# Four-layer graph network on one core: for the last 28 node tiles, a matrix of edge weights built beside the edge stage replaces the gathered rows of the attention pass

**Trace summary.** The page is one execution under the profiler, slowest core; times in us unless marked ns, Lnnn a source line. Parts: engine busy times, 40 slices in busy tenths (PEclk is TensorE's granted clock), DMA queues, the critical chain, the costliest instruction groups (busy, mean ns, idle before and its releaser), DMA issues.

```text
span 7535.1 us, 162540 instructions
## 1 busy us (share of the span) xinstructions
PE 5135.2 (68%) x62923; PEld 4645.7 (62%) x62923; DVE 2909.4 (39%) x5206; ACT 1256.8 (17%) x1584; POOL 3567.2 (47%) x3558
## 2 busy tenths in 40 slices
PE   7999999984444444444466346666656666999999
PEld 6999979982222222222255236566656656999999
DVE  7999941121111111111188534444444443211111
ACT  4777730000000000000066100000000000000000
POOL 2111100007777777777775477777777773000000
PEclk9999999996666666666699667777777777999999
DMA  4444438874333333333376124334334444899898
GB/s 144 181 183 183 183 133 272 279 221 114 91 97 93 95 97 91 97 94 94 90 240 194 45 50 107 105 96 113 106 95 113 105 104 121 267 292 288 289 299 271
DMA packets 559751, 1154.83 MB, mean 153 GB/s; under 512 B 155246, under 2 KB 367216, under 8 KB 546464
## 3 DMA queue, kind: packets, MB, share of 16 engines
q1 hardware_dynamic: 234592, 791.28, 32.7%
q10 hardware_dynamic: 215808, 242.43, 9.9%
q0 software_dynamic: 108896, 114.33, 8.0%
HBM read 898.83 MB, written 248.88 MB: 152 GB/s over the span
## 4 chain that ended last, share of the span: by engine, by line
POOL 37%; PE 30%; issue 19%; DVE 8%; ACT 2%; DMA 2%; DVEq 1%; POOLq 0%; SPq 0%; ACTq 0%; PEldq 0%
POOL gath L389 37%; PE banks L916 21%; DVE area L791 2%; PE banks L844 2%; PE banks L1020 2%; DVE gath L792 1%; DMA gath<-tab_l,idx 1%; PE banks L830 1%; DVE area L2026 1%; DVE gath L794 1%; ACT gath L1482 1%; DVE oneh L792 1%; ACT banks L1479 1%; PE banks L1010 1%; PE banks L1557 1%
## 5 line engine op out<-in xcount | busy, mean ns | idle before, releaser
L389 POOL DMA_INDIRECT gath<-tab_l,idx x3328 | 3143.3, 945 | 1724.9 <-issue 1716.1
L1656 PE MATMUL banks<-area,ones 128*128 128x448 f32 (+1 forms) x1040 | 675.2, 822 | 1202.7 <-DVE area L1968 1201.8
L1020 PE MATMUL banks<-oneh,gath 128*64 128x128 f32 x3328 | 682.8, 398 | 840.7 <-DMA gath<-tab_l,idx 800.2
L1656 PEld LDWEIGHTS banks<-area,ones 128*128 128x128 f32 x1040 | 307.7, 311 | 1528.9 <-issue 1528.3
L1020 PEld LDWEIGHTS banks<-oneh,gath 128*64 128x64 f32 x3328 | 645.6, 216 | 863.1 <-DMA gath<-tab_l,idx 822.2
L1968 DVE TENSOR_TENSOR area<-gath,banks 128x448 f32<-128x448 f32 (+1 forms) x256 | 138.9, 584 | 1658.8 <-DMA gath<-tab_l,idx 1646.4
L880 ACT CAST wide<-banks 128x784 uint16<-128x784 f32 x784 | 651.4, 859 | 228.3 <-PE banks L830 228.3
L844 PE MATMUL banks<-feat,wide 128*128 128x129 f16 x9604 | 671.4, 220 | 0.3 <-ACT wide L880 0.3
L844 PEld LDWEIGHTS banks<-feat,wide 128*128 128x128 fp8e4 x9604 | 606.6, 97 | 0.8 <-issue 0.5
L916 PE MATMUL banks<-wide,gath 128*128 128x128 f16 x9604 | 556.6, 220 | 4.9 <-DVE wide L690 2.6
L1093 DVE TENSOR_SCALAR oneh<-banks,group_w 128x128 f32<-128x128 f32 x1664 | 542.5, 405 | 33.6 <-DVE group_w L1089 33.1
(11 more groups left out here) (277 smaller groups left out, 6394.6 us busy)
## 6 DMA issues: line engine op xcount, KB each, us to landing
gath<-counts SPq DMA_DIRECT2D x294, 784.0 KB, 4.6
oneh<-counts SPq DMA_DIRECT2D x294, 784.0 KB, 4.6
counts<-wide SPq DMA_DIRECT2D x98, 1568.0 KB, 5.2
gath<-counts ACTq DMA_DIRECT2D x98, 784.0 KB, 4.8
area<-counts ACTq DMA_DIRECT2D x98, 784.0 KB, 4.9
area<-edge_feat SPq DMA_DIRECT2D x128, 448.0 KB, 4.3
gath<-tab_l,idx POOLq DMA_INDIRECT x3328
edge_h<-area ACTq DMA_DIRECT2D x128, 416.0 KB, 5.1
```

What stands on the lines that cost most here:

```text
L389: pool.indirect_dma_start(out=to[:, h, c, 0:H], out_offset=None, in_=table[:, :], in_offset=bass.IndirectOffsetOnAxis(ap=idx[:, slot, c:c ...
L1020: last = T.matmul(window[h][0:H, :], near[:, h, c, :], oneh[:, h, c, :], start=(c == 0), stop=(c == C - 1))
L1656: ins = T.matmul(bank[n][:, 0:(hi - lo) * H], ones[:, :], src[:, lo:hi, :].rearrange("p c f -> p (c f)"), start=first and lo == 0, stop=la ...
```

**Starting point.**

| stretch, us | PE | DVE | ACT | POOL | clock | DMA share | GB/s |
|---|---|---|---|---|---|---|---|
| counts, layer 0, 0 to 1680 | 1572.57 | 1027.48 | 772.12 | 163.39 | 0.99 | 0.57 | 199 |
| edge stage, 1680 to 3755 | 866.98 | 401.26 | 113.87 | 1568.44 | 0.66 | 0.37 | 96 |
| messages, rows of layer 2, 3755 to 4245 | 286.37 | 378.37 | 290.75 | 274.42 | 0.90 | 0.61 | 181 |
| attention pass, 4245 to 6310 | 1244.68 | 887.85 | 55.56 | 1560.97 | 0.77 | 0.38 | 97 |
| last block, hops, 6310 to 7535 | 1164.60 | 214.39 | 24.47 | 0.00 | 0.97 | 0.86 | 272 |

**Task.**

```python
# layer 1 (edge stage, then messages)
msg = _mlp(concat([x[row], edge_attr]), W1, b1, g1, be1)   # batch norm over all edges, SiLU
agg = segment_sum(msg, col) / max(cnt, 1)
x = layernorm(x + _mlp(concat([x, agg]), W2, b2, g2, be2))
# layer 2 (attention pass)
h = x @ weight + h_bias
x = layernorm(x + segment_sum(h[src] * attention, dst))
# layer 3: three hops of segment_sum(norm * h[src], dst), then h @ W + b; layernorm(x + ...)
```

**Modification.** For the last 28 tiles (4 of the 14 blocks) a matrix is built that holds, for every source node and every destination of those tiles, the summed attention weights, in two float16 halves. Beside 112 of the 128 groups of the edge stage, 8 entries each are made: VectorE writes one-hots of 32 entries' sources and destinations, TensorE multiplies them into 128 x 392 sums, ScalarE keeps the float16 high part, VectorE subtracts it from PSUM for the low part, and both go to DRAM (1.6 MB a group). The attention pass then gathers 93 groups instead of 128; beside the first 84 of them it loads the matrix in 196 chunks of 0.9 MB and multiplies each by 28 products. The last 28 tiles' blocks finish among the others, in a new order, with a turn every six groups instead of nine. The loops of both passes are written out. The edges' spans are gathered by GpSimd ahead of the edge stage, the attention weights are turned and stored beside the first dense block, and the residual of layer 2 goes through DRAM.

```diff
+MB, MT0 = 10, 10 * TB
+MT = NT - MT0
+GA = 93
+FIRST_U = 12
+NU = 4 * MT
+KEYS = 4 * NT
+CHUNKS = NT // ND_PAIR
+NC = MT * CHUNKS
+TURNS = ((0, 12), (1, 21), (10, 27), (2, 33), (3, 39), (11, 45), (4, 51), (5, 57), (12, 63), (6, 69), (7, 75), (8, 84),
+         (13, 88), (9, GA))
...
+            def entry_onehots(dve, u):
...
+                if u >= 2:
+                    dve.wait_ge(m_mm, 8 * (u - 1))
+                V.tensor_tensor(eq_m, numbers(P), field(0, P), ALU.is_equal).then_inc(m_eq, 1)
+                V.tensor_tensor(pair_m[v], numbers(KEYS), field(1, KEYS), ALU.is_equal)
+                dve.wait_ge(m_eq, u + 1)
+                V.tensor_tensor(low_m[v][0], eq_m, field(2, P), ALU.mult)
+                V.tensor_tensor(low_m[v][1], eq_m, field(3, P), ALU.mult).then_inc(m_oh, 1)
+
+            def low_of_entries(dve, n):
+                dve.wait_ge(m_hi, n + 1)
+                j, v = n % 8, n // 8 % 2
+                V.tensor_tensor(slab_m[v][1][:, :, 4 * j:4 * j + 4],
+                                bank[(5, 7)[n % 2]][:, 0:KEYS].rearrange("p (s d) -> p s d", d=D),
+                                slab_m[v][0][:, :, 4 * j:4 * j + 4], ALU.subtract).then_inc(m_lo, 1)
+
+            def edge_pass_dve(dve):
+                for q in range(GROUPS):
+                    h, i, u = q % 2, q // 2, q - FIRST_U
...
+                    last.then_inc(s_eh, 1)
...
+                    if 0 <= u - 1 < NU:
+                        for n in range(8 * u - 8, 8 * u):
+                            low_of_entries(dve, n)
+                    if 0 <= u < NU:
+                        if u % 16 == 0:
+                            entry_fields(dve, u // 16)
+                        if u % 4 == 0:
+                            dve.wait_ge(m_fld, u // 4 + 1)
+                        entry_onehots(dve, u)
...
+            def high_of_entries(act, n):
+                act.wait_ge(m_mm, n + 1)
+                j = n % 8
+                S.copy(slab_m[n // 8 % 2][0][:, :, 4 * j:4 * j + 4],
+                       bank[(5, 7)[n % 2]][:, 0:KEYS].rearrange("p (s d) -> p s d", d=D)).then_inc(m_hi, 1)
...
+            def entries_of(pe, n):
+                v, j, to = n // 8 % 2, n % 8, bank[(5, 7)[n % 2]][:, 0:KEYS]
+                if n >= 2:
+                    pe.wait_ge(m_lo, n - 1)
+                T.matmul(to, low_m[v][0][:, j, :], pair_m[v][:, j, :], start=True, stop=False)
+                T.matmul(to, low_m[v][1][:, j, :], pair_m[v][:, j, :], start=False, stop=True).then_inc(m_mm, 1)
+
+            def edge_pass_pe(pe, add_up):
...
+                    if 0 <= u < NU:
+                        pe.wait_ge(m_oh, u + 1)
+                        for n in range(8 * u, 8 * u + 8, 2):
+                            for k in range(2):
+                                entries_of(pe, n + k)
+                                next(beside, None)
+                    for _ in beside:
+                        pass
+                    pe.wait_ge(s_eh, q + RING + 1)
+                    add_up(0, ebuf[:, q % 2, :, :], False, False)
+                    pe.wait_ge(s_esq, q + 1)
+                    add_up(1, emsg[:, q % 2, :, :], False, False).then_inc(s_eacc[1], 1)
+                    if 0 <= q - FIRST_U < NU and (q - FIRST_U) % 4 == 0:
+                        fields_by_edge(pe, (q - FIRST_U) // 4)
...
+        def chunks_at(q):
+            return range(7 * q // 3, 7 * (q + 1) // 3) if q < 3 * MT else range(0)
...
+        def matrix_product(pe, n):
+            t, c = divmod(n, CHUNKS)
+            pe.wait_ge(m_in[n % 2], 16 * (n // 2 + 1))
+            if c == 0 and t > 0:
+                pe.wait_ge(m_ev, t)
+            entries = chunk_in[n % 2].rearrange("p (a k s d) -> p a k s d", a=2, k=4, d=BT)
+            for s in range(ND_PAIR):
+                for a in range(2):
+                    last = T.matmul(bank[4][:, 0:P].rearrange("p (k d) -> p k d", d=BT),
+                                    table_m[:, c * ND_PAIR + s, :, :].rearrange("p a f -> p (a f)"), entries[:, a, :, s, :],
+                                    start=(c == s == a == 0), stop=(c == CHUNKS - 1 and s == ND_PAIR - 1 and a == 1))
+            last.then_inc(m_done, 1)
...
+        def att_pass_pe(pe):
...
+            for q in range(GA):
+                att_group(pe, q)
+                for n in chunks_at(q):
+                    matrix_product(pe, n)
+                for n, j in parts_at(q):
+                    part_product(pe, n, j, turned)
+                    issued += 1
+                for n, st in steps_at(q):
+                    steps_pe(pe, n, st, issued)
+                    turned = L2_STEPS * n + (4 if st == 0 else 18)
...
+        def att_pass_sp(sp):
...
+                for n in chunks_at(q):
+                    if n + 2 < NC:
+                        sp.wait_ge(m_done, n + 1)
+                        matrix_in(sp, n + 2)
...
+            with pool.Fori(0, GA // RING) as j:
+                for slot in range(RING):
+                    one(None, slot % 2, slot, 16 * (first * (ITERS // 2) + j + 1), RING * j + slot + 3)
```

More of the change, by code:

```diff
@@ new lines, in gnn_program @@
+        x2_in = nod[:, 0, 1, :, :]
+        free_m = ([kept[:, k * P:(k + 1) * P] for k in range(4)] +
+                  [nod[:, 0, a, 2 * k:2 * k + 2, :].rearrange("p t f -> p (t f)") for a in (0, 2) for k in range(3)] +
+                  [wide[:, NP - (k + 1) * P:NP - k * P] for k in range(3)] + [wide[:, NP - GROUPS * C - P:NP - GROUPS * C]])
+        assert len(free_m) == 2 * TB and GROUPS * C - GA * C >= 3 * P
+        FEAT_D = MT0 * P + W
+        CW = ND_PAIR * P
+        chunk_in = [feat[:, FEAT_D + v * CW:FEAT_D + (v + 1) * CW].bitcast(f16) for v in range(2)]
@@ L210, in gnn_program @@
+        assert FEAT_D + 2 * CW == NP + W and 2 * BN >= GA * C
         near = flat_of(gath)[:, 0:2 * C * H].rearrange("p (s c f) -> p s c f", s=2, f=H)
@@ L961, in gnn_program, with steps_at, parts_at, groups_of @@
         L2_STEPS = 18
[L962 to L972, removed]
+        def steps_at(q):
+            return [(n, st) for n, (_, at) in enumerate(TURNS) for st in range(2) if at + st == q]
+        def parts_at(q):
+            out = []
+            for n, (_, at) in enumerate(TURNS[:-1]):
+                room = min(6, TURNS[n + 1][1] - at)
+                first = at + 2
+                room = room if TURNS[n + 1][1] - at >= 6 else 4 if n + 2 < len(TURNS) else 3
+                out += [(n, j) for j in range(NB) if first + j * room // NB == q]
+            return out
+        def groups_of(n):
+            b = TURNS[n][0]
+            return GA if b == MB - 1 else BEFORE + EACH * b
+        def l2_step(eng, n, step, work=None):
+            eng.wait_ge(l_turn, L2_STEPS * n + step)
+            if work is None:
+                eng.sem_inc(l_turn, 1)
+            else:
+                work(TURNS[n][0], 1).then_inc(l_turn, 1)
+        def part_load(act, i):
+            act.wait_ge(c_mm, i + 1)
+            b, j = TURNS[i // NB][0], i % NB
+            act.dma_start(part_in[j % 2], counts[j * TB:(j + 1) * TB, :, b * BW:(b + 1) * BW]
                           .rearrange("t p n -> p t n")).then_inc(c_in[j % 2], 16)
@@ L982, in keep_block @@
         def keep_block(k):
[L983 to L989, removed]
+            return lambda b, h: S.copy(parts[0][:, b * TB:(b + 1) * TB, :, :], block_rows[:, k % 2, :, :, :])
@@ new lines, in att_pass_act @@
+        def att_pass_act(act):
+            for h in range(2):
+                act.wait_ge(x_st[h], 16 * DITERS)
+            x2_load(act, 0)
+            part_load(act, 0)
+            part_load(act, 1)
+            for q in range(GA):
+                for n, j in parts_at(q):
+                    part_load(act, NB * n + j + 2)
+                for n, st in steps_at(q):
+                    steps_act(act, n, st)
+                if q == TURNS[KEPT_BACK][1] + 1:
+                    act.wait_ge(x3_st, 16 * KEPT_BACK)
+                    kept_b = [b for b, _ in TURNS[:KEPT_BACK]]
+                    for lo, hi in ((0, 8), (MB, MB + 3)):
+                        assert all(b in kept_b for b in range(lo, hi)) and len(kept_b) == 11
+                        act.dma_start(resid[:, lo * TB:hi * TB, :],
+                                      tab_x3[lo * BN:hi * BN, :].rearrange("(t p) f -> p t f", p=P)).then_inc(r_back, 16)
+            steps_act(act, NB - 1, 0)
+            steps_act(act, NB - 1, 1)
@@ L990, in early_act @@
             for j in range(NB):
                 if j + 2 < NB:
[L992 to L1002, removed]
+                    part_load(act, NB * (NB - 1) + j + 2)
@@ new lines, in steps_pe, with sums_by_node, products_by_node, last_weights @@
+        def steps_pe(pe, n, st, issued):
+            def sums_by_node(b, h):
+                for t in range(TB):
+                    last = T.matmul(bank[1][:, t * H:(t + 1) * H], sta[0:H, 1, t * P:(t + 1) * P], ident[0:H, 0:H],
+                                    start=True, stop=True)
```

(173 more changed lines are left out.)

448 lines of the change are left out of this document (335 added, 113 removed).

**Outcome.** Faster: a run takes 3.2% less time than it did.

The kernel takes 7294.57 us (7290.57 to 7296.53), against 7530.14 us before in the same series: a ratio of 0.9683, 95% interval 0.967 to 0.9697, so some 236 us less. The profiled execution's span went from 7535.1 to 7291.9 us, 243.2 less.

| stage, us | before | after | difference |
|---|---|---|---|
| until the edge stage's first gather | 1679.5 | 1680.4 | +0.9 |
| edge stage, first to last gather | 2076.0 | 2253.3 | +177.3 |
| to the attention pass's first gather | 473.5 | 482.1 | +8.6 |
| attention pass, first to last gather | 2079.2 | 1649.2 | -430.0 |
| to the end | 1226.9 | 1226.9 | 0.0 |

The account below looks back on a forecast made before the run. The prediction took GpSimd's gathers, 16.2 us a group, to bound both passes before the change. It summed -415 (attention pass), +260 (edge stage) and +25 (norm turns, preparation) to -130, so 7400 us, range 7130 to 7630.

Parts of the forecast that it names:

- The attention pass: Attention pass: 18.3 us for 72 groups and 16.5 for 21, 1665 us against 2079, about -415 us.
- TensorE's products for the rows, the parts and the chunks: Attention pass: 5.4 us a group for rows, 2.9 a part, 1.7 a chunk, with 2.33 of each: 16.1 us.
- The edge stage: Edge stage: making the entries stretches the gathers' 16.2 us a group to 18.5 for 112 groups, about +260 us.
- 14.7 us of work: Edge stage, VectorE per group: 3.2 us own work, 7.1 for one-hot operations, 4.4 for eight remainders.
- the wait for fields: Edge stage: every fourth group VectorE waits some 5.8 us for fields that stand behind TensorE's sums.
- The one-hots: Edge stage: four one-hot operations on VectorE write 6208 elements a group, about 7.1 us.
- The wait for casts: Edge stage: passing through ScalarE's cast makes a group's eight entries cost VectorE 7 us rather than 4.4.
- the round over two banks: Edge stage: each entry passes from TensorE to ScalarE to VectorE over only two banks, about 1 us a round.
- The larger norm turns and the preparation: Larger norm turns and preparation together: about 25 us added.
- The way to the slower side: Both passes stretch to 20 us a group, +425, -220 and +25, ending at 7760 us; chance of slower 0.29.

**Why the prediction held, and where its size was off.**

**The main cause.** The kernel is 236 us faster because the attention pass gathers 93 groups instead of 128 and so takes 430 us less from its first gather to its last, while the edge stage, which makes the matrix, takes 177 us longer, and the stretch between them 9 us (243 us in all in the profiled executions). That the pass goes by its gathers is seen once nothing else holds it: with the matrix's loads spread over the group its 93 groups took 1516.5 us, 16.3 us each, and before the change the 128 took 2079.2 us, 16.2 us each. With the making of the entries left out and everything else kept, the kernel took 7109 us instead of 7295 and the edge stage's gathers 2076 us as before: the cost is the making of the entries, the eight 128 x 392 blocks of the matrix made beside each group, and not the stored bytes.

**The direction and the bound.** The forecast said that gathers at 16.2 us a group bound both passes before, that the change fills the idle engines of both, and that the attention pass gains more than the edge stage loses. All three held: a gather still takes 0.944 us, and in both passes it now also waits for an engine, VectorE in one and TensorE in the other.

**The attention pass** was forecast at 1665 us and took 1649: -430 where -415 was said. The number is better than its parts. For a busy group the forecast added TensorE's products for the rows, the parts and the chunks to 16.1 us and left 2.2 for norm steps and waits, 18.3 in all. From 4650 to 5800 us it was 18.1 (826 gathers in 1150 us), but as 14.6 and 3.5: the products of the rows took 3.6 us a group instead of 5.4 (304 ns each at a clock of 0.91, where 402 ns had been read before the change, at 0.77), and the rest was longer. That the two errors cancel is luck.

The mechanism was named but not separated. TensorE's busy time and the waits for loads, with two buffers for each stream, stood side by side in the forecast, with a rate near the 272 GB/s of the kernel's last stage. The runs separate them. With 4 of 28 products in each chunk the kernel took 7224 us, with an eighth of each chunk loaded 7175, and with the same bytes and products in another order (a part between two chunks) 7165, where the pass ran at 16.3 us a group. In this last run every product and every byte was still there. So neither TensorE's work nor the bytes alone, but loads asked for in bursts that two buffers couldn't cover, held the pass at 17.9 us a group (4450 to 5900 us). The new order closes the waits and raises the clock together, and no run tells the shares apart.

A late load can cost twice. In the timeline of TensorE after the change (start us, us, operation, idle before and releaser) the 49 products of a part take 2.90 us, and 5.41 us right behind a wait:

```profile
5001.65 2.90 PE L1145 MATMUL banks<-area,gath 128*128 128x128 f16 x49
5007.83 5.41 PE L1145 MATMUL banks<-area 128*128 128x128 f16 x49 [3.28 <-DMA area<-counts]
...
5019.42 2.90 PE L1145 MATMUL banks<-area,gath 128*128 128x128 f16 x49
5022.16 2.90 PE L1145 MATMUL banks<-area 128*128 128x128 f16 x49
```

The granted clock was 0.50 from 5007.8 to 5013.2 us, the lower of its two levels (1.2 GHz), after a wait of 3.28 us for counts, and 1.00 from 5019.4 to 5025.0. The Trainium skill says so of such loops ("TensorE: Matmul & The Clock Gate", section "HAM oscillation"): bursts of products that wait for transfers in between start again on the slow clock. By that rule, a change of order that closes the waits also wins back clock; the trace agrees, 0.94 with chunks and parts by turns against 0.91 without, both from 4650 to 5800 us.

**The edge stage** is the step that missed: 18.5 us a group and +260 us were forecast, and it took 17.8 and +177, which is most of the distance between the forecast sum of -130 and the -236 measured. VectorE's list did pace the stage: from its first addition in one group to that in the next it took 17.13 us where it waited for no fields and 20.10 where it did (2804 to 2842 us), and three of the one to one of the other make 17.9. The forecast's terms for VectorE, 14.7 us of work, 2.6 of waits for ScalarE's casts and 1.45 for the fields, add up to 18.75, of which it took 18.5. Measured from 2000 to 3600 us they were 14.1, 3.0 and 0.6: the first two errors nearly cancel, and the mis-sized term is the wait for fields, the edges' sources, destinations and weights that TensorE lays out for four groups at a time behind its sums for the batch norm. It was put at 5.8 us in every fourth group and was 55.3 us in 22 waits, 2.5 us each.

The eight sums of a group had kept TensorE busy for 5.8 us before ((369.0 + 279.8) us over 111 groups) and did for 3.5 after ((171.9 + 143.9) us over 89):

```profile
L1656 PE MATMUL banks<-area,ones 128*128 128x448 f32 x444 | 369.0, 932 | 1049.2 <-DVE area L1968 1049.2
L1656 PE MATMUL banks<-area,ones 128*128 128x384 f32 x444 | 279.8, 726 | 0.0
...
L2043 PE MATMUL banks<-area,ones 128*64 128x448 f32 x356 | 171.9, 564 | 0.0
...
L2043 PE MATMUL banks<-area,ones 128*64 128x384 f32 x356 | 143.9, 486 | 0.0
```

A 448-column product fell from 932 to 564 ns. That is the clock and not the product's new shape (64 output rows instead of 128): with the making of the entries left out, at a clock of 0.65 in the stage, the new shape took 981 ns:

```profile
L2033 PE MATMUL banks<-area,ones 128*64 128x448 f32 x396 | 265.6, 981 | 934.8 <-DVE area L2423 934.8
```

In one group of the changed kernel (2804.4 to 2818 us) the clock was 0.51 up to 2812 us, while TensorE made the entries with one gap of 1.13 us, and 1.00 from there on, where the sums run. The sums began at 2813.6 us, 1.2 us before VectorE was done with the entries; so part of them was hidden as well.

The one-hots were sized well: 3136 float16 elements took 3413 ns, 0.92 a nanosecond, close to the 0.88 that the 1664-element one-hot of before gave (1892 ns). An operation on float16 that reads only SBUF does better here, 6272 elements in 3.42 us. The Trainium skill names a reason ("VectorE: DVE Perf Modes", section "Why PSUM operands drop a tier"): with a float32 operand in PSUM such an operation runs one element a cycle. The trace agrees as far as it goes, since the one-hots' fields lie in PSUM as float32. They are also repeated one by one along the innermost axis, where the faster operation's are not, and no run separates the two.

The wait for casts was sized well too (7 us for the eight entries were said, 7.5 were measured from the first remainder to the end of the last, 2807.3 to 2814.8 us), but its reason was half of it. The forecast put it to the round over two banks: TensorE's two products of an entry, ScalarE's cast, VectorE's remainder, and the bank is free again. With the remainder cut from 0.57 to 0.21 us, entries still came every 1.08 us (7203 us for the kernel, the edge stage 92 of its 177 us shorter); only with TensorE's edge products moved behind the entries as well did they come every 0.83 us, and the stage fell to the gathers' pace (7119 us). TensorE's list, at the half clock, took 2.16 us for two entries. The round took 1.65 us with the short remainder, so about 2.0 with the whole one, which is an estimate (1.65 + 0.36), as the new order was not run with it. The two were about equally long, and shortening one of them shows the other.

**The rest.** The larger norm turns and the preparation were put at 25 us. Outside the two passes 9.5 us were added; what the norm turns cost lies within the attention pass, and no run separates it. The last block and the hops are unchanged to 0.1 us. The way to the slower side, both passes at 20 us a group, didn't come: they ran at 17.8 and 17.7 in the mean.

**What to carry to other kernels.**

Work moved beside a stage bound by another engine is not free below that engine's pace: add up each engine's list a group in program order, with what it waits for inside the group, and compare that with the pace. When two waits are about equally long, cutting one shows only a part; cut both before dropping either from the theory. A product's time read where the clock is low doesn't carry over to a stage where TensorE has more to do (932 against 564 ns here). When loads are two deep, spread their uses evenly over the group before asking whether the bandwidth is short.

**What the runs showed of the hardware.**

The attention pass carried 281 GB/s from 5000 to 5400 us, with 321 gathers in it at their own pace of 1.25 us, once the loads were spread: loads at that rate didn't slow the gathers' issue. TensorE's granted clock changed inside a single group of the edge stage, 0.51 and then 1.00, so that the same 392-column product stands in one group with 0.53 and 0.33 us.
